# Finer output staging in a field-pair interaction kernel: a ring of 12 half tiles, and Strassen pairs stored in quarters

## The chip, the cores and the metric

One core of a Trainium2 chip runs the kernel. The metric is the device time of one execution in microseconds (us); the time of a kernel is the median of its runs.

## What is computed

For 16 fields of 256 numbers each and a batch of 2048, every pair of fields i < j has a 256x256 weight matrix and a bias row. For each of the 120 pairs the output is the first field's row times the weight, times the second field's row element by element, plus the bias, all in float32.

```python
row_idx, col_idx = np.triu_indices(NUM_FIELDS, k=1)
p = emb_inputs[:, row_idx]
q = emb_inputs[:, col_idx]
out = jnp.einsum('bpe,pef->bpf', p, weight) * q + bias
```

The inputs are laid out on the host with the embedding first, so that the core sees transposed fields, 2x2 blocks of each weight, and an output of (pair, embedding, batch).

## The kernel before

The batch is cut into two blocks of 1024 columns. Within a block the kernel goes through rows: a row is one first field i with all its pairs (i, j), from short rows to long ones. Each float32 operand is split into a high and a low part, and three matrix products (high-high, high-low, low-high) stand for one.

A *unit* is one pair of one block: two output chunks of 128 embedding numbers by 1024 batch columns, two tiles of 512 KB. A unit is made in one of two ways. A *plain* unit takes 24 matmuls of 512 columns. A *Strassen* unit treats weight and field as 2x2 blocks and takes seven block products, 21 matmuls, with sums of blocks in place of the eighth product. A *turn* is one plain unit, and in rows of at least five pairs, after one or two plain turns, one Strassen unit and one plain unit interleaved, 45 matmuls. There are 146 turns, 94 of them with a Strassen unit. The code is written out by hand for each engine, and semaphores order the engines among each other; every engine goes through its own list of instructions in order.

In a Strassen turn, TensorE (PE) issues `product` (L327) for the seven block products and `plain` (L317) for the quarters of the plain unit, alternately. The products lie in four banks of PSUM named `parts`, the plain unit in `sums`. VectorE (DVE) multiplies what is done by the second field and writes it to `staged` in SBUF: the four quarters of the Strassen pair are C11 (L685), C22 (L692), C12 (L701) and C21 (L704), and between them come the two tiles of the plain unit (`multiply`, L655). DVE also forms sums in PSUM (L680, L689) and the low parts of fields. PE's second product of a turn overwrites the bank of C12, so it waits for L701 of the turn before.

The bias is added in place. ScalarE (ACT) adds it to the plain unit's first tile (`add_bias`, L453) and to the Strassen pair's two tiles (`add_strassen_biases`, L461); GpSimd (POOL) adds it to the plain unit's second tile (L586). ACT also copies products (L442, L448) and rounds the high parts of weights (L390, L396, L402, L409) and of fields; GpSimd subtracts them for the low parts. SyncE (SP) issues weight loads (`load_weights` L247, `load_strassen_weights` L253) and all stores (L261 and L271) in program order, each behind a wait for its bias. ACT issues the field loads on its own DMA queue (L472, L478).

`staged` is a ring of six tiles of 1024 columns. Tiles are numbered in program order, four per Strassen turn and two per plain turn; in a Strassen turn the pair's tiles come first, top (C11 and C12) and bottom (C21 and C22), then the two plain ones. Before DVE writes a tile it waits until the tile six numbers earlier has been stored:

```python
def free_tile(o):
    if o >= STAGES:
        dve.wait_ge(stored[o % STAGES], 16 * (o // STAGES))
```

A Strassen tile is full only when its second half is multiplied near the end of the turn. Its bias stands in ACT's list of the next turn, behind `copy_p1`, `copy_p5` and a field load (`add_strassen_biases(turn.before)`; in a row's last turn at that turn's end), and its store in SP's list of the next turn, behind the weight loads and the store of the plain unit's second tile (`store_late`).

## Time and profile before

| | us |
|---|---|
| median of 3 runs | 1320.98 |
| lowest and highest run | 1319.36, 1328.62 |
| the profiled execution | 1323.83 |
| its span, first to last instruction | 1322.0 |

The profile is of one execution. An engine's busy time is the time in which it works on instructions; matmuls are pipelined and their ends are modelled. A wait is the idle time of an engine just before an instruction, put down to what ended it. "A<-B" in a tile name means that A is written from B. A DMA lands when its last part is in place.

### The profile page before, as it was taken

The page shows a single profiled execution, that of the slowest core. Times are in us where ns is not written, and L with a number is a line of the kernel's source. Part 1 is how long each engine was busy: PE and PEld are TensorE (multiplying, and loading weights), DVE is VectorE, ACT ScalarE, POOL GpSimd, SP SyncE. Part 2 cuts the span into 40 slices and gives each one's busy share as a digit, 9 for nine tenths or more (in the row PEclk, how much of TensorE's full clock was granted, in tenths as well). Part 3 has the DMA queues.
Part 4 walks back from the last instruction along what each step waited for, and adds up shares of the span by engine and source line. Part 5 has one row for each costly group of instructions (what it writes and reads, how often), then busy time and mean ns, then how long its engine had stood idle before and what let it go on. Part 6 is the DMA issues. An engine that isn't in the chain of part 4 may idle for free.

```text
span 1322.0 us, 16763 instructions
## 1 busy us (share of the span) xinstructions
PE 1275.8 (97%) x5498; PEld 1033.2 (78%) x5498; DVE 927.8 (70%) x1093; ACT 763.1 (58%) x1099; POOL 834.1 (63%) x954
## 2 busy tenths in 40 slices
PE   9999999999999999998899999999999999999987
PEld 7788778778877887776678888788887778788766
DVE  5688777768676766674466887777676767676745
ACT  4466656647655665664454666566566555656554
POOL 3566767666666666664544767676776667666753
PEclk9999999999999999998899999999999999999999
DMA  9867778677776677667778777777676767677775
GB/s 312 311 215 283 282 270 296 241 278 265 261 268 245 242 253 280 255 239 259 278 280 309 250 279 281 279 288 290 241 289 243 273 238 271 240 272 259 257 254 207
DMA packets 113430, 351.46 MB, mean 266 GB/s; under 512 B 12096, under 2 KB 12224, under 8 KB 113344
## 3 DMA queue, kind: packets, MB, share of 16 engines
q1 hardware_dynamic: 105184, 318.94, 66.1%
q10 hardware_dynamic: 8160, 31.46, 7.6%
q8 instruction: 44, 0.72, 0.2%
q14 instruction: 42, 0.34, 0.1%
HBM read 98.69 MB, written 251.66 MB: 265 GB/s over the span
## 4 chain that ended last, share of the span: by engine, by line
PE 61%; DMA 15%; DVE 10%; issue 6%; POOL 4%; ACT 3%; SPq 0%; POOLq 0%; DVEq 0%; ACTq 0%
PE sums L317 33%; PE parts L327 24%; DMA out<-staged 14%; DVE staged L655 5%; PE parts L317 4%; POOL staged L586 3%; ACT staged L461 2%; DMA w_raw<-wt 2%; DVE t_raw L638 1%; DVE t_split L620 1%; DVE staged L701 1%; POOL w_strassen L572 1%; DVE staged L704 1%; SPq L261 0%; DVE x_split L614 0%
## 5 line engine op out<-in xcount | busy, mean ns | idle before, releaser
L317 PE MATMUL sums<-x_split,w_plain 128*128 128x512 f32 x3264 | 812.2, 392 | 8.0 <-DVE staged L655 4.5
L317 PEld LDWEIGHTS sums<-x_split,w_plain 128*128 128x128 f32 x3264 | 614.0, 189 | 145.4 <-issue 13.9
L586 POOL TENSOR_SCALAR staged<-staged,biases 128x1024 f32<-128x1024 f32 x146 | 247.0, 1692 | 321.7 <-DVE staged L655 321.7
L655 DVE TENSOR_TENSOR staged<-sums,fields 128x1024 f32<-128x1024 f32 x272 | 331.4, 1220 | 136.4 <-DMA out<-staged 107.5
L327 PE MATMUL parts<-t_split,w_strassen 128*128 128x512 f32 x1128 | 324.3, 396 | 24.4 <-DVE staged L701 20.7
L327 PEld LDWEIGHTS parts<-t_split,w_strassen 128*128 128x128 f32 x1128 | 209.6, 189 | 83.3 <-issue 34.1
L453 ACT ACTIVATE staged<-staged,biases 128x1024 f32<-128x1024 f32 x146 | 168.1, 1152 | 126.0 <-DVE staged L655 120.6
L327 PE MATMUL parts<-x_split,w_strassen 128*128 128x512 f32 x846 | 237.6, 389 | 0.0
L461 ACT ACTIVATE staged<-staged,biases 128x1024 f32<-128x1024 f32 x188 | 205.9, 1146 | 0.0
L547 POOL TENSOR_TENSOR w_plain<-w_raw,w_plain 128x512 fp32r<-128x512 f32 x146 | 190.7, 1306 | 12.3 <-ACT w_plain L390 11.6
L327 PEld LDWEIGHTS parts<-x_split,w_strassen 128*128 128x128 f32 x846 | 158.8, 188 | 33.1
L572 POOL TENSOR_TENSOR w_strassen<-ws_raw,w_strassen 128x384 fp32r<-128x384 f32 x94 | 96.0, 1021 | 126.0 <-ACT w_strassen L409 125.9
L409 ACT CAST w_strassen<-ws_raw 128x384 fp32r<-128x384 f32 x94 | 48.4, 515 | 199.9 <-PE parts L327 199.9
L685 DVE TENSOR_TENSOR staged<-parts,fields 128x512 f32<-128x512 f32 x94 | 64.9, 691 | 116.6 <-PE parts L327 108.3
L402 ACT CAST w_strassen<-s_raw 128x384 fp32r<-128x384 f32 x94 | 48.4, 515 | 148.3 <-PE parts L327 131.1
L680 DVE TENSOR_TENSOR parts<-parts,p 128x512 f32<-128x512 f32 x94 | 65.5, 697 | 88.9 <-PE parts L327 88.8
L390 ACT CAST w_plain<-w_raw 128x512 fp32r<-128x512 f32 x146 | 90.2, 618 | 36.8 <-DMA w_raw<-wt 35.2
L578 POOL TENSOR_TENSOR w_strassen<-s_raw,w_strassen 128x384 fp32r<-128x384 f32 x94 | 95.7, 1018 | 14.3 <-ACT w_strassen L402 13.5
L614 DVE TENSOR_TENSOR x_split<-fields,x_split 128x1024 fp32r<-128x1024 f32 x60 | 75.3, 1266 | 6.6 <-ACT x_split L424 6.5
L692 DVE TENSOR_TENSOR staged<-parts,fields 128x512 f32<-128x512 f32 x94 | 65.0, 692 | 10.6 <-DVE parts L689 0.9
L689 DVE TENSOR_TENSOR parts<-parts,p 128x512 f32<-128x512 f32 x94 | 64.9, 691 | 2.2 <-PE parts L327 2.2
L701 DVE TENSOR_TENSOR staged<-parts,fields 128x512 f32<-128x512 f32 x94 | 63.9, 680 | 0.0
(27 smaller groups left out, 836.0 us busy)
## 6 DMA issues: line engine op xcount, KB each, us to landing
out<-staged SPq DMA_DIRECT2D x480, 512.0 KB, 4.6
w_raw<-wt SPq DMA_DIRECT2D x146, 256.0 KB, 4.4
fields<-xt ACTq DMA_DIRECT2D x30, 1024.0 KB, 7.6
ws_raw<-wt SPq DMA_DIRECT2D x94, 256.0 KB, 4.5
fields<-xt SPq DMA_DIRECT2D x3, 1024.0 KB, 10.6
fields<-xt SPq DMA_DIRECT2D x2, 512.0 KB, 5.7
biases<-bt SPq DMA_DIRECT2D x1, 120.0 KB, 10.1
```

The lines of the kernel that those rows point to most:

```text
L317: mm = pe.matmul(sums[:, m, tile(t)] if own else parts[:, TILES * m + t], w_plain[:, u.n % 2, w, PLAIN_BLOCK[m][c]], x_split[:, turn.row % ...
L327: mm = pe.matmul(parts[:, bank], w_strassen[:, w, weights], samples(x), start=(opens and w == HI and x == HI), stop=(closes and w == LO), ...
L390: nc.scalar.copy(w_plain[:, n % 2, HI], w_raw[:, n % 2]).then_inc(w_hi_ready, 1)
L453: nc.scalar.activation(staged[:, o % STAGES], staged[:, o % STAGES], ACTF.Identity, bias=biases[:, CHUNKS * u.pair:CHUNKS * u.pair + 1]).t ...
L461: nc.scalar.activation(staged[:, o % STAGES], staged[:, o % STAGES], ACTF.Identity, bias=biases[:, column:column + 1]).then_inc(s_biased, 1)
L547: nc.gpsimd.tensor_tensor(w_plain[:, n % 2, LO], w_raw[:, n % 2], w_plain[:, n % 2, HI].bitcast(F32), ALU.subtract).then_inc(w_lo_ready, 1)
L572: nc.gpsimd.tensor_tensor(w_strassen[:, LO, A12:S4 + 1], ws_raw[:, n % 2, A12:A21 + 1], w_strassen[:, HI, A12:S4 + 1].bitcast(F32), ALU.su ...
L578: nc.gpsimd.tensor_tensor(w_strassen[:, LO, S1:S3 + 1], s_raw[:], w_strassen[:, HI, S1:S3 + 1].bitcast(F32), ALU.subtract).then_inc(s123_l ...
L586: nc.gpsimd.tensor_scalar(staged[:, o % STAGES], staged[:, o % STAGES], 1.0, biases[:, column:column + 1], ALU.mult, ALU.add).then_inc(bia ...
L614: nc.vector.tensor_tensor(x_split[:, row % 2, LO, :, tile(t)], fields[:, slot_of(i), :, tile(t)], x_split[:, row % 2, HI, :, tile(t)].bitc ...
L655: nc.vector.tensor_tensor(staged[:, o % STAGES], done, fields[:, slot_of(u.j), m], ALU.mult).then_inc(multiplied, 1)
L701: nc.vector.tensor_tensor(staged[:, top, tile(1)], parts[:, C12_BANK], second(s, 0, 1), ALU.mult).then_inc(s_multiplied, 1)
```

## The change

The ring has 12 halves of 512 columns instead of six tiles of 1024, in the same space. A Strassen turn uses eight halves, numbered C11, C22, first plain tile (two halves), C12, C21, second plain tile (two halves), in the order in which DVE fills them; a plain turn uses four. Since a plain tile's two halves may have been held by two single ones, a table (`FREED_BY`) is made while the program is built: for each tile or half, which stores must have landed.

Each quarter of a Strassen pair has its own bias on ACT and its own store of 256 KB, with rows of 2 KB. C11 and C22 get their bias and store in their own turn, C12 and C21 in the next. The plain unit's tiles stay whole, with 512 KB stores, and the second one's bias stays on GpSimd. At the end of a row the biases of C12 and C21 move from the last turn into the first turn of the next row.

```diff
@@ -19,7 +19,7 @@
-STAGES = 6
+STAGES = 12
...
@@ -96,8 +96,8 @@
-            turn.tile = tile
-            tile += 4 if s else 2
+            turn.half = half
+            half += 8 if s else 4
...
@@ -156,6 +155,39 @@
     return not periods(turn.row) and turn.plain.n % 2 == 1
+
+
+C11, C22, C12, C21 = 0, 1, 4, 5
+PARTS = {C11: (0, 0), C22: (1, 1), C12: (0, 1), C21: (1, 0)}
+
+
+def plain_half(turn, m):
+    return turn.half + ((2, 6) if turn.strassen else (0, 2))[m]
+
+
+def stores_to(slot):
+
+    starts = [h for t in TURNS for h in [plain_half(t, 0), plain_half(t, 1)] +
+              ([t.half + part for part in PARTS] if t.strassen else [])]
+    return sum(h % STAGES == slot for h in starts)
+
+
+FREED_BY = {}
+
+
+def count_stores():
+    counts, holder = [0] * STAGES, [None] * STAGES
+    for t in TURNS:
+        plain = [(plain_half(t, m), 2) for m in range(CHUNKS)]
+        single = [(t.half + part, 1) for part in PARTS] if t.strassen else []
+        for h, length in sorted(plain + single):
+            FREED_BY[h] = sorted({holder[(h + k) % STAGES] for k in range(length)} - {None})
+            counts[h % STAGES] += 1
+            for k in range(length):
+                holder[(h + k) % STAGES] = (h % STAGES, counts[h % STAGES])
+
+
+count_stores()
 
...
@@ -223,6 +255,13 @@
 
+        def plain_stage(turn, m):
+            h = plain_half(turn, m) % STAGES
+            return staged[:, h:h + TILES].rearrange("p t b -> p (t b)")
+
+        def block_tile(blk, t):
+            return slice(COLS * blk + BANK * t, COLS * blk + BANK * (t + 1))
+
         def block_cols(blk):
@@ -256,20 +295,21 @@
             def store_plain(turn, m):
-                u, o = turn.plain, turn.tile + (2 if turn.strassen else 0) + m
+                u, h = turn.plain, plain_half(turn, m) % STAGES
                 sp.wait_ge(biased[m], u.n + 1)
-                sp.dma_start(out_cols[:, u.pair, m, block_cols(u.blk)], staged[:, o % STAGES]
-                             ).then_inc(stored[o % STAGES], 16)
+                sp.dma_start(out_cols[:, u.pair, m, block_cols(u.blk)], plain_stage(turn, m)).then_inc(stored[h], 16)
+
+            def store_part(turn, part, count):
+                u, h = turn.strassen, (turn.half + part) % STAGES
+                m, t = PARTS[part]
+                sp.wait_ge(s_biased, 4 * u.n + count)
+                sp.dma_start(out_cols[:, u.pair, m, block_tile(u.blk, t)], staged[:, h]).then_inc(stored[h], 16)
 
             def store_late(turn):
+                if turn.strassen:
+                    store_part(turn, C12, 3)
+                    store_part(turn, C21, 4)
                 store_plain(turn, 1)
-                u = turn.strassen
-                if u:
-                    for m in range(CHUNKS):
-                        o = turn.tile + m
-                        sp.wait_ge(s_biased, CHUNKS * u.n + m + 1)
-                        sp.dma_start(out_cols[:, u.pair, m, block_cols(u.blk)], staged[:, o % STAGES]
-                                     ).then_inc(stored[o % STAGES], 16)
 
@@ -291,10 +331,13 @@
                     store_late(turn.before)
+                if s:
+                    store_part(turn, C11, 1)
+                    store_part(turn, C22, 2)
                 store_plain(turn, 0)
             store_late(TURNS[-1])
-            for o in range(STAGES):
-                sp.wait_ge(stored[o], 16 * len(range(o, TILE_COUNT, STAGES)))
+            for h in range(STAGES):
+                sp.wait_ge(stored[h], 16 * stores_to(h))
 
@@ -448,18 +491,23 @@
             def add_bias(turn):
-                u, o = turn.plain, turn.tile + (2 if turn.strassen else 0)
+                u, tile_of = turn.plain, plain_stage(turn, 0)
+                column = CHUNKS * u.pair
                 act.wait_ge(multiplied, CHUNKS * u.n + 1)
-                nc.scalar.activation(staged[:, o % STAGES], staged[:, o % STAGES], ACTF.Identity,
-                                     bias=biases[:, CHUNKS * u.pair:CHUNKS * u.pair + 1]).then_inc(biased[0], 1)
-
-            def add_strassen_biases(turn):
-                s = turn.strassen
-                for m in range(CHUNKS):
-                    o, column = turn.tile + m, CHUNKS * s.pair + m
-                    act.wait_ge(s_multiplied, 4 * s.n + 3 + m)
-                    nc.scalar.activation(staged[:, o % STAGES], staged[:, o % STAGES], ACTF.Identity,
-                                         bias=biases[:, column:column + 1]).then_inc(s_biased, 1)
+                nc.scalar.activation(tile_of, tile_of, ACTF.Identity, bias=biases[:, column:column + 1]
+                                     ).then_inc(biased[0], 1)
+
+            def add_part_bias(turn, part, count):
+                s, h = turn.strassen, (turn.half + part) % STAGES
+                column = CHUNKS * s.pair + PARTS[part][0]
+                act.wait_ge(s_multiplied, 4 * s.n + count)
+                nc.scalar.activation(staged[:, h], staged[:, h], ACTF.Identity, bias=biases[:, column:column + 1]
+                                     ).then_inc(s_biased, 1)
+
+            def add_late_biases(turn):
+                if turn.strassen:
+                    add_part_bias(turn, C12, 3)
+                    add_part_bias(turn, C21, 4)
 
@@ -502,6 +550,8 @@
                     load_ahead(turn)
+                    if turn.before:
+                        add_late_biases(turn.before)
                     if rounds_next(turn):
@@ -520,8 +570,7 @@
                 load_ahead(turn)
-                if turn.period > 0:
-                    add_strassen_biases(turn.before)
+                add_late_biases(turn.before)
                 if s.n + 1 < len(STRASSEN):
@@ -534,11 +583,12 @@
                     round_row(turn.row + 1, 1)
+                add_part_bias(turn, C11, 1)
+                add_part_bias(turn, C22, 2)
                 if s.n + 1 < len(STRASSEN):
                     round_a12(s.n + 1)
                 add_bias(turn)
-                if turn.last:
-                    add_strassen_biases(turn)
+            add_late_biases(TURNS[-1])
 
...
@@ -641,22 +691,25 @@
 
-            def free_tile(o):
-                if o >= STAGES:
-                    dve.wait_ge(stored[o % STAGES], 16 * (o // STAGES))
+            def free_half(h):
+                for slot, count in FREED_BY[h]:
+                    dve.wait_ge(stored[slot], 16 * count)
 
             def multiply(turn, m):
-                u, o = turn.plain, turn.tile + (2 if turn.strassen else 0) + m
-                free_tile(o)
+                u = turn.plain
+                free_half(plain_half(turn, m))
                 dve.wait_ge(plain_done, CHUNKS * u.n + m + 1)
                 done = sums[:, m]
                 if borrows(turn):
                     done = parts[:, TILES * m:TILES * (m + 1)].rearrange("p t b -> p (t b)")
-                nc.vector.tensor_tensor(staged[:, o % STAGES], done, fields[:, slot_of(u.j), m], ALU.mult
+                nc.vector.tensor_tensor(plain_stage(turn, m), done, fields[:, slot_of(u.j), m], ALU.mult
                                         ).then_inc(multiplied, 1)
 
-            def second(u, m, t):
-                return fields[:, slot_of(u.j), m, tile(t)]
+            def multiply_part(turn, part, bank):
+                s, (m, t) = turn.strassen, PARTS[part]
+                free_half(turn.half + part)
+                nc.vector.tensor_tensor(staged[:, (turn.half + part) % STAGES], parts[:, bank],
+                                        fields[:, slot_of(s.j), m, tile(t)], ALU.mult).then_inc(s_multiplied, 1)
 
...
@@ -680,17 +732,13 @@
                     wait_second(dve, s)
-                    free_tile(turn.tile)
                     dve.wait_ge(side_done, 3 * s.n + 2)
-                    nc.vector.tensor_tensor(staged[:, top, tile(0)], parts[:, C11_BANK], second(s, 0, 0), ALU.mult
-                                            ).then_inc(s_multiplied, 1)
+                    multiply_part(turn, C11, C11_BANK)
 
                     dve.wait_ge(chain_done, 4 * s.n + 3)
                     nc.vector.tensor_tensor(parts[:, other], parts[:, chain], p5[:], ALU.add).then_inc(c22_added, 1)
-                    free_tile(turn.tile + 1)
                     dve.wait_ge(c22_added, s.n + 1)
-                    nc.vector.tensor_tensor(staged[:, bottom, tile(1)], parts[:, other], second(s, 1, 1), ALU.mult
-                                            ).then_inc(s_multiplied, 1)
+                    multiply_part(turn, C22, other)
                 wait_second(dve, u)
@@ -698,11 +746,9 @@
                     dve.wait_ge(side_done, 3 * s.n + 3)
-                    nc.vector.tensor_tensor(staged[:, top, tile(1)], parts[:, C12_BANK], second(s, 0, 1), ALU.mult
-                                            ).then_inc(s_multiplied, 1)
+                    multiply_part(turn, C12, C12_BANK)
                     dve.wait_ge(chain_done, 4 * s.n + 4)
-                    nc.vector.tensor_tensor(staged[:, bottom, tile(0)], parts[:, chain], second(s, 1, 0), ALU.mult
-                                            ).then_inc(s_multiplied, 1)
+                    multiply_part(turn, C21, chain)
                 if turn.first and periods(turn.row):
```

The order on DVE in a Strassen turn in the middle of a row, before, with the waits of each instruction; `stored_N` is the semaphore of ring place N, and `parts`, `sums` and `staged` are the buffers named above:

```order
L680 TENSOR_TENSOR parts<-parts,p 128x512 [waits chain_done,copied]
L685 TENSOR_TENSOR staged<-parts,fields 128x512 [waits side_done,stored_2,slot_landed_8]
L689 TENSOR_TENSOR parts<-parts,p 128x512 [waits chain_done]
L692 TENSOR_TENSOR staged<-parts,fields 128x512 [waits c22_added,stored_3]
L655 TENSOR_TENSOR staged<-sums,fields 128x1024 [waits plain_done,stored_4,slot_landed_7]
L701 TENSOR_TENSOR staged<-parts,fields 128x512 [waits side_done]
L704 TENSOR_TENSOR staged<-parts,fields 128x512 [waits chain_done]
L655 TENSOR_TENSOR staged<-sums,fields 128x1024 [waits plain_done,stored_5]
```

The same turn after:

```order
L732 TENSOR_TENSOR parts<-parts,p 128x512 [waits chain_done,copied]
L711 TENSOR_TENSOR staged<-parts,fields 128x512 [waits stored_4,side_done,slot_landed_8]
L739 TENSOR_TENSOR parts<-parts,p 128x512 [waits chain_done]
L711 TENSOR_TENSOR staged<-parts,fields 128x512 [waits stored_5,c22_added]
L705 TENSOR_TENSOR staged<-sums,fields 128x1024 [waits plain_done,stored_6,slot_landed_7]
L711 TENSOR_TENSOR staged<-parts,fields 128x512 [waits stored_8,side_done]
L711 TENSOR_TENSOR staged<-parts,fields 128x512 [waits stored_9,chain_done]
L705 TENSOR_TENSOR staged<-sums,fields 128x1024 [waits plain_done,stored_10]
```

Before, two quarters and the two plain tiles wait for a store each; after, all four quarters and both plain tiles do, and the places count halves.

SP's order in one such turn, before (`biased_1` is GpSimd's bias, `s_biased` the Strassen biases, `biased_0` the plain unit's first tile):

```order
L247 DMA w_raw<-wt 128x512 [waits w_lo_ready]
L253 DMA ws_raw<-wt 128x512 [waits a12_lo_ready]
L261 DMA out<-staged 128x1024 [waits biased_1]
L271 DMA out<-staged 128x1024 [waits s_biased] x2
L261 DMA out<-staged 128x1024 [waits biased_0]
```

SP's order in one such turn, after:

```order
L286 DMA w_raw<-wt 128x512 [waits w_lo_ready]
L292 DMA ws_raw<-wt 128x512 [waits a12_lo_ready]
L306 DMA out<-staged 128x512 [waits s_biased] x2
L300 DMA out<-staged 128x1024 [waits biased_1]
L306 DMA out<-staged 128x512 [waits s_biased] x2
L300 DMA out<-staged 128x1024 [waits biased_0]
```

The weight loads keep their place. The stores of the last turn's C12 and C21 come ahead of its second plain tile, and those of this turn's C11 and C22 ahead of its first plain tile.

ACT's order in one such turn, before (copies, biases, then casts of the next weights):

```order
L442 COPY parts<-parts 128x512 [waits s_multiplied,chain_done]
L448 COPY p<-parts 128x512 [waits c22_added,side_done]
L461 ACTIVATE staged<-staged,biases 128x1024 [waits s_multiplied] x2
L396 CAST w_strassen<-ws_raw 128x128 [waits chain_done,ws_landed_0]
L390 CAST w_plain<-w_raw 128x512 [waits plain_done,w_landed_1]
L402 CAST w_strassen<-s_raw 128x384 [waits chain_done,s_summed]
L409 CAST w_strassen<-ws_raw 128x384 [waits chain_done,s_summed]
L453 ACTIVATE staged<-staged,biases 128x1024 [waits multiplied]
```

ACT's order in one such turn, after:

```order
L485 COPY parts<-parts 128x512 [waits s_multiplied,chain_done]
L491 COPY p<-parts 128x512 [waits c22_added,side_done]
L504 ACTIVATE staged<-staged,biases 128x512 [waits s_multiplied] x2
L439 CAST w_strassen<-ws_raw 128x128 [waits chain_done,ws_landed_0]
L433 CAST w_plain<-w_raw 128x512 [waits plain_done,w_landed_1]
L445 CAST w_strassen<-s_raw 128x384 [waits chain_done,s_summed]
L504 ACTIVATE staged<-staged,biases 128x512 [waits s_multiplied] x2
L452 CAST w_strassen<-ws_raw 128x384 [waits chain_done,s_summed]
L497 ACTIVATE staged<-staged,biases 128x1024 [waits multiplied]
```

Two half biases stand where two whole ones stood, and two more stand ahead of the cast of the last weight blocks (L409 before, L452 after).

## Rows read from the trace of the kernel before

**Rows 1.** The page: busy time by engine, granted clock in 40 slices.

```profile
PE 1275.8 (97%) x5498; PEld 1033.2 (78%) x5498; DVE 927.8 (70%) x1093; ACT 763.1 (58%) x1099; POOL 834.1 (63%) x954
...
PEclk9999999999999999998899999999999999999999
```

**Rows 2.** Who waited for whom, PE: us in total, times, longest.

```profile
PE parts L327 <- DVE staged L701: 20.7, 13, 4.0
PE sums L317 <- DVE staged L655: 4.5, 5, 1.6
...
PE sums L317 <- issue: 2.3, 2, 1.6
```

**Rows 3.** Line L271, Strassen stores: who waited (us, times), and landing.

```profile
  DVE staged L655: 107.5, 77
...
DMA to landing us min/median/max: 3.5/5.2/9.9
```

**Rows 4.** Timeline around 600 us: start, us, instruction, idle time before.

```profile
594.61 1.37 SPq L271 DMA_DIRECT2D out<-staged  x2
...
603.27 1.23 DVE L655 TENSOR_TENSOR staged<-sums,fields 128x1024 f32<-128x1024 f32 x1 [4.06 <-DMA out<-staged]
604.42 0.68 DVE L701 TENSOR_TENSOR staged<-parts,fields 128x512 f32<-128x512 f32 x1
...
605.24 0.95 PE L327 MATMUL parts<-t_split,w_strassen 128*128 128x512 f32 x3 [2.82 <-DVE staged L701]
```

**Rows 5.** Windows, PE, slow stretches: window, length, busy, clock, DMA share, GB/s.

```profile
606.02:609.43 3.41, 3.41 (x10) 0.50 0.84 240
...
1281.86:1285.27 3.41, 3.41 (x8) 0.50 0.62 203
sum 17.06, PE 15.45; mean PE 3.86
```

**Rows 6.** Line L271 between 300 and 590 us: landing of its stores.

```profile
DMA to landing us min/median/max: 3.6/5.1/8.8
```

**Rows 7.** Line L271 between 600 and 660 us: landing of its stores.

```profile
DMA to landing us min/median/max: 7.7/8.7/9.9
```

**Rows 8.** The chain of work, in time: start, length, what.

```profile
32.06 5.44 PE sums L317 x24
```

**Rows 9.** Timeline of the last 22 us: the last biases and Strassen stores.

```profile
1313.35 2.17 ACT L461 ACTIVATE staged<-staged,biases 128x1024 f32<-128x1024 f32 x2
...
1315.04 1.12 POOL L586 TENSOR_SCALAR staged<-staged,biases 128x1024 f32<-128x1024 f32 x1 [9.07 <-DVE staged L655]
1316.56 1.26 SPq L271 DMA_DIRECT2D out<-staged  x2
```

**Rows 10.** The tile staged after 1316 us: landing of its three stores.

```profile
DMA to landing us min/median/max: 2.7/3.6/4.4
```

**Rows 11.** ACT by line: shapes, count | busy, mean ns | idle before.

```profile
L461 ACT ACTIVATE staged<-staged,biases 128x1024 f32<-128x1024 f32 x188 | 205.9, 1146 | 0.0
...
L436 ACT CAST t_split<-t_raw 128x512 fp32r<-128x512 f32 x88 | 50.5, 620 | 15.2 <-DVE t_raw L641 10.6 <-DVE t_raw L629 2.8 <-DVE t_raw L632 1.8
...
L409 ACT CAST w_strassen<-ws_raw 128x384 fp32r<-128x384 f32 x94 | 48.4, 515 | 199.9 <-PE parts L327 199.9
```

**Rows 12.** Windows, all engines busy; at the end clock, DMA share, GB/s.

```profile
614.00:617.00 3.00, 3.00 (x15) 2.44 (x13) 0.13 (x1) 0.51 (x1) 1.29 (x2) 1.00 1.03 421
605.00:619.00 14.00, 12.10 (x45) 9.54 (x45) 5.33 (x8) 5.57 (x9) 6.55 (x9) 0.88 0.78 263
300.00:500.00 200.00, 196.59 (x856) 159.45 (x855) 141.88 (x175) 121.94 (x181) 133.70 (x161) 1.00 0.73 260
603.30:605.50 2.20, 0.26 (x1) 0.29 (x2) 2.20 (x3) 0.97 (x1) 0.00 (x0) 1.00 0.11 45
```

**Rows 13.** DMA view of 885.5 to 886.5 us: packets and their sizes.

```profile
DMA packets 208, 0.39 MB, mean 385 GB/s; under 512 B 22, under 2 KB 22, under 8 KB 208
```

**Rows 14.** Who waited for whom between 600 and 664 us, PE.

```profile
PE parts L327 <- DVE staged L701: 12.4, 5, 3.4
```

More of the change, by code:

```diff
@@ L61, in __init__ @@
         self.period = None
-        self.tile = 0
+        self.half = 0
 FIRST_FACTORS = [FIELDS - 3, FIELDS - 2] + list(range(FIELDS - 4, -1, -1))
@@ L83, in all_turns @@
 def all_turns():
-    turns, plain, strassen, tile = [], 0, 0, 0
+    turns, plain, strassen, half = [], 0, 0, 0
     for row in range(BLOCKS * ROWS):
@@ L118 @@
 END_OF_ROW = {t.row: t for t in TURNS if t.last}
-TILE_COUNT = TURNS[-1].tile + (4 if TURNS[-1].strassen else 2)
 def slot_of(f):
@@ L182, in interaction_kernel @@
         biases = sbuf("biases", [P, PAIRS * CHUNKS], F32)
-        staged = sbuf("staged", [P, STAGES, COLS], F32)
+        staged = sbuf("staged", [P, STAGES, BANK], F32)
         p5 = sbuf("p5", [P, BANK], F32)
@@ L582, in add_bias @@
             def add_bias(turn):
-                u, o = turn.plain, turn.tile + (2 if turn.strassen else 0) + 1
+                u, tile_of = turn.plain, plain_stage(turn, 1)
                 column = CHUNKS * u.pair + 1
                 pool.wait_ge(multiplied, CHUNKS * (u.n + 1))
-                nc.gpsimd.tensor_scalar(staged[:, o % STAGES], staged[:, o % STAGES], 1.0,
-                                        biases[:, column:column + 1], ALU.mult, ALU.add).then_inc(biased[1], 1)
+                nc.gpsimd.tensor_scalar(tile_of, tile_of, 1.0, biases[:, column:column + 1], ALU.mult, ALU.add
+                                        ).then_inc(biased[1], 1)
             low_weights(0)
@@ L674, in _ @@
                 if s:
-                    top, bottom = turn.tile % STAGES, (turn.tile + 1) % STAGES
                     chain, other = R1 + s.n % 2, R1 + (s.n + 1) % 2
```

## The prediction

> **What bounds the kernel now.** I read the page's first two parts first: TensorE (PE) is busy for 97% of the span and its clock falls below full speed in two slices of forty [rows 1]. So the matmuls set the time, and a change that touches only staging, biases and stores can pay only where a matmul stands still or runs slowly. Next comes the view of who waited for whom, for PE alone: the two largest entries are waits for VectorE (DVE), 20.7 us in 13 waits for the multiplication at L701 and 4.5 us in 5 for the one at L655 [rows 2]. Why is DVE late there? The view of the Strassen stores (L271) says who waits for them: DVE at L655, 107.5 us in 77 waits [rows 3]. Most of that is hidden from PE, since 77 waits on DVE leave only 18 on PE.
>
> The timeline around 600 us shows one link complete [rows 4]. The two Strassen stores of a turn are issued from 594.61 on; L655 starts at 603.27, after 4.06 us of idle time that the landing of the first one ended, so that landing took 8.6 us. Then come L701 (604.42) and, after 2.82 us without a matmul, the second product of the next turn (605.24). Each such halt has a second price: in four stretches the granted clock is 0.50, the 1.2 GHz level instead of 2.4, right after a halt of this kind; PE is busy for 15.45 us in them [rows 5].
>
> **Part 1: the ring.** Before, the first tile of a turn's plain product takes the ring place of the previous turn's top Strassen tile. That tile gets its bias only in the turn under way, behind two copies on ScalarE (ACT), and its store is issued after the second plain tile's. In the turn shown that is at 594.61, and L655 wanted the place at 603.27 - 4.06 = 599.2: 4.6 us were allowed. The landing took 5.1 us as a median between 300 and 590 us, and 7.7 to 9.9 us between 600 and 660 [rows 6, 7]. So ordinarily DVE is a little late, which its own slack hides, and in the second stretch the wait reaches PE.
>
> Afterwards each tile takes the place of one at least a turn older. The shortest distance is the second plain tile's, which takes the place of the previous turn's first plain tile: that store is issued just after the turn's end and the place is wanted at the end of the next. A turn without halts is 45 matmuls; 24 of them take 5.44 us [rows 8], so it lasts 10.2 us and some 9.5 are allowed. All other places have 12 us or more by the same counting. Of the 188 Strassen stores the median landed in 5.2 us and the slowest in 9.9 [rows 3]. I therefore let all store waits of DVE go, and with them PE's 20.7 + 4.5 = 25.2 us. What is late next on DVE is the matmul it multiplies, which is as it should be.
>
> **Part 2: the clock.** The four stretches at 0.50 all follow a halt that goes. Work that took 15.45 us there needs half at the full clock: 7.7 us back.
>
> **Part 3: the end.** At the end a plain tile and two Strassen stores of 512 KB each are issued one after the other, the last two from 1316.56 on, and the last, at about 1317.0, lands 4.4 us later, at 1321.4 [rows 9, 10]. Afterwards two stores of 256 KB go out before the last plain tile, because their biases on ACT take about 0.6 us each after 1313.35 and are done near 1314.6, while the bias on GpSimd ends at 1315.04 + 1.12 = 1316.16. The plain store goes last, at 1316.2, with nothing left in front of it; the fastest of these three stores landed in 2.7 us. End: 1318.9 instead of 1321.4, so 2.5 us.
>
> **Part 4: ACT.** Two biases of 1146 ns become four of 128x512 per Strassen turn. No such bias is in the trace. The nearest rows are the cast of 128x512 at 620 ns and half of 1146, 573 ns; I take 620 [rows 11]. That is 4 x 0.62 - 2 x 1.146 = 0.19 us more per Strassen turn, or 18 us over 94 turns. They lie beside PE: two of the four now stand where ACT waits before the cast at L409, 199.9 us over 93 turns, 2.15 us each, and 1.24 us fit. The other two stand where 2.3 us stood, so the weight casts behind them come 1 us sooner. I price this at 0. Without that cover the cast L409, and GpSimd behind it, would come late (third rival).
>
> In the first plain turn of a row the last quarter biases are now behind the weight cast (0.6 us) instead of ahead of it; their stores have over a turn to land. 0 as well.
>
> **Part 5: the stores.** 188 stores of 512 KB become 376 of 256 KB with rows of 2 KB. A stretch of plain stores moves 421 GB/s at a DMA share of 1.03 [rows 12]; one of almost only weight loads (208 packets, 0.39 MB, so 2 KB each) moves 385 GB/s [rows 13]. A store of that size is not in the trace. The lower bound is no change; the upper one is that a half-size store occupies the engines as long as a full one (second rival). I take the weight loads' rate, the nearest row: 1.05 MB per Strassen turn cost 1.05/385 - 1.05/421 = 0.23 us more DMA time. In an ordinary stretch the DMA share is 0.73, so a turn of 10.2 us uses 7.5 and there is room. In the turns that also load a field (ACT queue, 1 MB) the share is 0.78 over 14 us, 10.9 us per turn [rows 12], against the 10.2 us that PE would need. There the transfers fall behind by 0.9 us per turn, and by the code's table of reloads five such turns follow each other at the end of the first block: up to 4.6 us. The ring's slack absorbs part; I charge 2 us.
>
> SP keeps its weight loads directly behind the first plain store, as the order shows, and its two more stores per turn are issued while it would wait for a bias: 0. DVE has six waits for stores per Strassen turn instead of four, all on semaphores that are long up: 0.
>
> The Trainium skill speaks against Part 5. "DMA: Bandwidth & Descriptors", section "Rules for kernel authors", asks for at least 1 MiB per DMA and for small ones to be joined, and its "Anatomy of one DMA" gives each about 2 us of fixed cost. By that, 188 more DMAs in a row would be an estimated 376 us; the stretch at 421 GB/s consists of 512 KB stores that follow each other with the engines full, so this trace overlaps that cost for such stores. Whether it does for 256 KB stores no run here shows yet.
>
> **Sum**, against the profiled execution (1323.83 us, span 1322.0): 25.2 + 7.7 + 2.5 - 2 = 33.4 us, hence 1290.4. The median of the runs shown is 2.85 us lower than this execution; the forecast for it is 1320.98 - 33.4 = 1287.6, rounded to 1288.
>
> **Rivals.**
> First: the stretch with the field loads stays bound by DMA. For it: 0.78 share while PE halts, and loads and stores mixed move only 263 GB/s. Against: between 603.3 and 605.5 the engines move almost nothing, a share of 0.11 [rows 12], so the bound is one store's latency and not yet the rate. Then PE's 12.4 us of waits in 600 to 664 us [rows 14] stay, and half of the busy time at 0.50 in the first three stretches, (15.45 - 3.41)/2 = 6.0 [rows 5]: the gain is 33.4 + 2 - 18.4 = 17.0, the time 1304.
>
> Second, the other side: a half-size store occupies the DMA engines as long as a 512 KB one, 524 KB / 421 GB/s = 1.25 us. Each Strassen turn then carries 2 x 1.25 = 2.5 us more, 7.5 + 2.5 = 10.0 us of transfers. If a share of 0.78 is what a turn can hold, the turn takes 12.8 instead of 10.2 us: 94 x 2.6 = 244 us, less the 35 gained, some 1530 us. It decides from the point where 10.2 x 0.78 = 8.0 us per turn is passed, 0.25 us per additional store; I expect 0.115. Against it: the 2 KB weight loads run at 385 GB/s. (The Trainium skill's fixed cost per DMA, on the page and in the section named above, would act in this way.)
>
> Third: the waits go, but another takes their place. DVE's multiplication of the second quarter (L692 before) now stands in front of ACT's cast L409, and GpSimd's last weight part follows that cast. If the second quarter came later than the last chain product, each Strassen turn could lose a few tenths: 0.3 x 94 = 28 us, leaving 1316. Against it: the 2.15 us of idle time before L409.
>
> The change does what it says by its own order of instructions, so that rival has nothing for it.
>
> **How the numbers follow.** Forecast 0.76, first rival 0.14, third 0.06, second 0.04. The range reaches up to the first rival, 1304. Downwards: no DMA charge (2), the 2.3 us that PE waits with no releaser named [rows 2], and up to 6 us, a guess, for halts too short for the view: some 10 us in all, 1277. A measurement of this kernel tells about 1% from no change, 13 us. Faster by over 1%: forecast and most of the first rival, 0.88. Within 1%: the third and the rest, 0.08. Slower: 0.04.
>
> **What would show it.** Right: DVE's waits for stores at its plain multiplications fall from 107.5 us to under 15, PE's waits for L701 and L655 to under 5, the two slices with 8 tenths of the clock are gone, and PE's busy share rises to 98%. Part 5 is wrong if the DMA share rises by over 0.04 beyond what the shorter span gives. The first rival shows as a store wait of DVE in the turns of the field loads only; the third as PE waiting for w_strassen from GpSimd. The forecast fails if PE stands still as long as before with DVE free, or if stores land later than a turn after their issue.

## The result, and the profile after

The changed kernel takes 1265.67 us (median of 4 runs, 1265.05 to 1268.97) against 1322.61 us before (4 runs): a ratio of 0.957, 95% interval 0.953 to 0.961. The forecast was 1288 in a range of 1277 to 1304. The direction was right and the gain, 57 us, was 1.7 times the 33 predicted, so the time lies below the range.

The page of the changed kernel, the lines that answer to [rows 1], and its DMA queue and stores (queue: packets, MB, share of 16 engines; stores: count, KB, us to landing):

```profile
PE 1251.9 (99%) x5498; PEld 1032.1 (82%) x5498; DVE 936.1 (74%) x1093; ACT 808.2 (64%) x1287; POOL 834.1 (66%) x954
...
PEclk9999999999999999999999999999999999999999
...
q1 hardware_dynamic: 132256, 318.95, 69.6%
...
out<-staged SPq DMA_DIRECT2D x292, 512.0 KB, 4.7
out<-staged SPq DMA_DIRECT2D x376, 256.0 KB, 3.4
```

The span is 1263.3 us. PE is busy for 99% of it, at the full clock in every slice. Its list of waits, answering to [rows 2], is complete in four lines:

```profile
PE parts L360 <- POOL w_plain L597: 2.6, 1, 2.6
PE parts L384 <- DVE t_split L714: 1.5, 1, 1.5
PE sums L360 <- DVE x_split L664: 0.9, 3, 0.4
PE parts L370 <- DVE parts L732: 0.4, 2, 0.2
```

PE no longer waits for a multiplication into `staged` (L705 and L711 now). DVE's list has no wait for a store left, where [rows 3] had 107.5 us; its longest waits before these two lines are for the matmuls that it multiplies:

```profile
DVE staged L711 <- PE parts L370: 113.8, 86, 1.7
...
DVE staged L705 <- PE sums L360: 64.0, 138, 1.8
```

The stores did not become quick. The view of the 256 KB stores (L306) gives the first of the next two lines, that of the 512 KB stores (L300) the second; the slowest land as late as those of [rows 3]:

```profile
DMA to landing us min/median/max: 2.2/3.4/9.7
```

```profile
DMA to landing us min/median/max: 2.6/4.7/10.7
```

Where did the time come from? The windows from PE's first matmul to its last, before and then after (length, busy, count, clock, DMA share, GB/s; after also with two stretches of the middle):

```profile
1.45:1313.60 1312.15, 1275.81 (x5498) 0.99 0.74 266
```

```profile
1.45:1257.50 1256.05, 1251.93 (x5498) 1.00 0.78 279
300.00:500.00 200.00, 200.00 (x884) 1.00 0.76 271
582.00:650.00 68.00, 68.00 (x300) 1.00 0.96 337
```

The span is 58.7 us shorter: 1312.15 - 1256.05 = 56.1 between PE's first and last matmul, and 2.6 after the last. Of the 56.1, PE's idle time gives 36.3 - 4.1 = 32.2 and its *busy* time 1275.8 - 1251.9 = 23.9, for the same 5498 matmuls. Most of that second number is what the prediction lacked. Between 300 and 500 us the changed kernel runs 884 matmuls and the kernel before 856 [rows 12], both at the full clock. By 5.44/24 = 0.227 us each [rows 8] the missing 28 are 6.3 us, while the row of before shows only 3.4 us idle: part of each halt is booked as busy time. A short halt of the kernel before shows how:

```profile
316.24 1.52 PE L317 MATMUL sums<-x_split,w_plain 128*128 128x512 f32 x6
...
318.02 0.93 PE L327 MATMUL parts<-t_split,w_strassen 128*128 128x512 f32 x3 [0.26 <-DVE t_split L620]
```

Six matmuls that start 0.227 us apart would make room for the next after 1.36 us, at 317.60. They are recorded with 1.52 us, because one matmul is recorded with 0.39 us and overlaps the next. The next starts at 318.02: PE loses 0.42 us, and the view of waits shows 0.26. A halt of under 0.16 us would not appear in it at all. The three matmuls behind the halt take 0.93 us, where 2 x 0.227 + 0.39 = 0.84 would be expected; that too is busy time.

### The profile page after: what moved, and what is told of

Same layout as the page of the kernel before. It is cut to its first block, busy times and chain, and to the rows that moved or that the text cites. A ratio compares the mean times of both kernels' runs of the same rounds, so it can differ in the third digit from the quotient of the medians.

```text
span 1263.3 us, 17363 instructions
## 1 busy us (share of the span) xinstructions
PE 1251.9 (99%) x5498; PEld 1032.1 (82%) x5498; DVE 936.1 (74%) x1093; ACT 808.2 (64%) x1287; POOL 834.1 (66%) x954
## 3 DMA queue, kind: packets, MB, share of 16 engines
q1 hardware_dynamic: 132256, 318.95, 69.6%
## 4 chain that ended last, share of the span: by engine, by line
PE 96%; DMA 1%; issue 1%; POOL 1%; SPq 0%; DVE 0%; ACT 0%; POOLq 0%; DVEq 0%
PE sums L360 57%; PE parts L370 35%; PE parts L360 4%; DMA w_raw<-wt 1%; DVE staged L705 0%; POOL staged L636 0%; SPq L295 0%; DVE x_split L664 0%; POOL w_plain L597 0%; POOLq L198 0%; SPq L321 0%; POOL w_strassen L628 0%; ACT x_split L467 0%; POOL w_strassen L622 0%; SPq L316 0%
## 5 line engine op out<-in xcount | busy, mean ns | idle before, releaser
L360 PE MATMUL sums<-x_split,w_plain 128*128 128x512 f32 x3264 | 803.5, 389 | 1.0 <-DVE x_split L664 0.9
L705 DVE TENSOR_TENSOR staged<-sums,fields 128x1024 f32<-128x1024 f32 x272 | 332.9, 1224 | 67.1 <-PE sums L360 64.0
L711 DVE TENSOR_TENSOR staged<-parts,fields 128x512 f32<-128x512 f32 x376 | 250.2, 686 | 119.6 <-PE parts L370 113.8
L370 PE MATMUL parts<-t_split,w_strassen 128*128 128x512 f32 x1128 | 317.0, 389 | 0.4 <-DVE parts L732 0.4
L504 ACT ACTIVATE staged<-staged,biases 128x512 f32<-128x512 f32 x376 | 261.3, 721 | 27.7 <-DVE staged L711 27.7
L497 ACT ACTIVATE staged<-staged,biases 128x1024 f32<-128x1024 f32 x146 | 167.9, 1150 | 55.0 <-DVE staged L705 50.4
L452 ACT CAST w_strassen<-ws_raw 128x384 fp32r<-128x384 f32 x94 | 48.5, 516 | 53.1 <-PE parts L370 53.1
L485 ACT COPY parts<-parts 128x512 f32<-128x512 f32 x94 | 53.7, 571 | 37.4 <-PE parts L370 37.2
L479 ACT CAST t_split<-t_raw 128x512 fp32r<-128x512 f32 x88 | 51.1, 621 | 21.7 <-DVE t_raw L691 16.5
```

The lines of the kernel that those rows point to most:

```text
L360: mm = pe.matmul(sums[:, m, tile(t)] if own else parts[:, TILES * m + t], w_plain[:, u.n % 2, w, PLAIN_BLOCK[m][c]], x_split[:, turn.row % ...
L370: mm = pe.matmul(parts[:, bank], w_strassen[:, w, weights], samples(x), start=(opens and w == HI and x == HI), stop=(closes and w == LO), ...
L497: nc.scalar.activation(tile_of, tile_of, ACTF.Identity, bias=biases[:, column:column + 1]).then_inc(biased[0], 1)
L504: nc.scalar.activation(staged[:, h], staged[:, h], ACTF.Identity, bias=biases[:, column:column + 1]).then_inc(s_biased, 1)
L705: nc.vector.tensor_tensor(plain_stage(turn, m), done, fields[:, slot_of(u.j), m], ALU.mult).then_inc(multiplied, 1)
L711: nc.vector.tensor_tensor(staged[:, (turn.half + part) % STAGES], parts[:, bank], fields[:, slot_of(s.j), m, tile(t)], ALU.mult).then_inc( ...
```

## The experiments

The theory after the result (A): the whole gain between PE's first and last matmul hangs on DVE's waits for stores, the part in the busy time and the small waits for t_split and L680 included. Its rival (B): the ring gives the named waits and the clock, and the rest comes from the biases' new places on ACT. Two further questions were the price of 256 KB stores and whether the size of the ring matters or the time that it allows a store. The times of all runs (the store waits are all waits of DVE for the landing of a store; before, 107.5 + 7.9 + 0.3 = 115.7 us):

| run | median us | ratio to before [95%] | DVE's store waits, us | matmuls in 300 to 500 us |
|---|---|---|---|---|
| e1_fields14_ring6 | 1318.00 | 0.998 [0.996, 1.000] | 97.2 | 861 |
| e2_fields14_ring8 | 1270.17 | 0.961 [0.959, 0.963] | none | 884 |
| e3_split_bias | 1320.13 | 0.999 [0.997, 1.001] | 100.5 | 859 |
| e9_split_bias_first | 1287.54 | 0.973 [0.970, 0.976] | 36.8 | 882 |
| e4_after_ring10 | 1268.24 | 0.959 [0.955, 0.962] | 9.9 | 884 |
| e5_after_ring8 | 1276.62 | 0.965 [0.963, 0.968] | 42.5 | 882 |
| e6_after_late | 1273.27 | 0.962 [0.960, 0.965] | 22.0 | 882 |
| e7_after_all256 | 1267.94 | 0.959 [0.957, 0.961] | none | 884 |
| e8_spread_first | 1264.57 | 0.953 [0.951, 0.956] | none | 884 |
| e10_after_again | 1267.18 | 0.955 [0.952, 0.958] | none | 884 |

### The ring alone: e1_fields14_ring6 and e2_fields14_ring8

Two more whole tiles take 8 KB in each partition of SBUF. Both runs free that space by leaving field 15 out: it is not loaded, and field 14 is read in its place, so their outputs differ from the reference while the count of matmuls and stores stays. The edit of the control on the kernel before, shortened, and the one line that the second run adds:

```diff
-SLOTS = FIELDS - 1
+SLOTS = FIELDS - 2
...
-    return max(f - 1, 0)
+    return min(max(f - 1, 0), SLOTS - 1)
...
-STAGES = 6
+STAGES = 8
```

> The kernel before, with field 15 left out: it is not loaded (two loads of 1 MB fewer), and wherever it is the second factor, field 14 is read in its place. This frees 8 KB per partition and is the control for the next run. Both theories: as before, 1315 to 1325 us, with DVE's store waits at L655 near 100 us and PE's start-to-start loss near 60 us.

> The control with a ring of eight whole tiles instead of six, nothing else: biases, 512 KB stores and their order as before. Each tile then takes the place of the same tile of two turns earlier. Theory A (all 57 us come from the waits for stores, and the small waits for t_split and for L680 hang on them too): 1263 to 1274 us, DVE's store waits under 10 us, PE's waits for t_split and L680 gone. Rival B (the ring gives only the named waits and the clock, some 35 us, and the rest comes from the biases' new places on ACT): 1280 to 1290 us, with the waits for t_split still there.

The windows of the control, then of the run with eight tiles:

```profile
1.45:1303.40 1301.95, 1269.92 (x5498) 0.99 0.74 267
300.00:500.00 200.00, 196.88 (x861) 1.00 0.72 259
```

```profile
1.45:1260.50 1259.05, 1253.58 (x5498) 1.00 0.76 276
300.00:500.00 200.00, 200.00 (x884) 1.00 0.73 267
```

The ring alone takes 1318.0 to 1270.2 us. PE's busy time falls by 16.3 us and its idle time by 26.6, with the same biases and the same 512 KB stores. PE's four waits for t_split at its Strassen products (0.9 us in the control) are gone; the one of 1.5 us at another line (L340) stays, as in every run. For the line that was L680, two waits of 0.4 us in all are left, of four with 1.1. Both times lie where A expected them, and B falls. Between the last matmul and the end it has 1268.9 - 1260.5 = 8.4 us, as before (1322.0 - 1313.6); so the ring does not give the 2.6 us at the end, which leaves the order and size of the last stores.

### The biases alone, then with the stores' order: e3_split_bias and e9_split_bias_first

```diff
-                if turn.period > 0:
-                    add_strassen_biases(turn.before)
+                add_late_biases(turn.before)
...
+                add_part_bias(turn, 0, 0, 1)
+                add_part_bias(turn, 1, 1, 2)
                 if s.n + 1 < len(STRASSEN):
                     round_a12(s.n + 1)
```

> The kernel before with the biases alone changed: each quarter of a Strassen pair has its own bias on ACT at the places of the changed kernel, but ring of six tiles, 512 KB stores and their order as before. Late biases are then 1.2 us long instead of 2.3, so each Strassen store can be issued up to about 1 us sooner. Theory A: DVE's store waits shrink by up to that per wait but stay, 1285 to 1312 us; waits for t_split shrink only with them. Rival B: PE's waits for t_split and L680 go although store waits stay, and some 20 us are gained without them.

No gain that can be told from none: both theories had expected one, A a time of 1285 to 1312 us. The timeline of one turn shows why (start, us, instruction):

```profile
301.29 1.34 ACT L460 ACTIVATE staged<-staged,biases 128x512 f32<-128x512 f32 x2
301.52 1.50 POOL L592 TENSOR_SCALAR staged<-staged,biases 128x1024 f32<-128x1024 f32 x1 [1.81 <-DVE staged L661]
303.04 0.34 SPq L261 DMA_DIRECT2D out<-staged  x1
303.43 1.42 SPq L271 DMA_DIRECT2D out<-staged  x2
```

ACT is sooner, but SP waits for GpSimd's bias at 303.0 and only then comes to the Strassen stores. The next run moves them ahead of that wait:

```diff
             def store_late(turn):
-                store_plain(turn, 1)
                 u = turn.strassen
                 if u:
...
+                store_plain(turn, 1)
```

> The run with split biases on the ring of six tiles, and in addition the two Strassen stores of 512 KB go ahead of the second plain tile's store, which waits for GpSimd. In the trace with split biases alone ACT was done with the first late half 0.7 us after 301.3 while its store went out at 303.4, behind the plain tile's at 303.0. Theory A: the Strassen stores go out about 1.3 us sooner and the wait of the first plain tile shrinks by that much; most of the 73 waits, 1.3 us in the mean, fall under DVE's slack, while the waits of 3 to 5 us in the turns with field loads stay at 2 to 4 us: 1295 to 1312 us. If a Strassen store's order did not matter: 1318 to 1322 us.

One turn of it:

```profile
296.41 1.34 ACT L460 ACTIVATE staged<-staged,biases 128x512 f32<-128x512 f32 x2
297.16 0.95 SPq L270 DMA_DIRECT2D out<-staged  x2
298.16 0.91 SPq L261 DMA_DIRECT2D out<-staged  x1
```

The store follows ACT's start by 0.75 us instead of 2.1, and the kernel gains 34 us on a ring of six whole tiles, more than the expected range allowed. The order of SP's waits was a large part of what made the ring late. The new order with whole biases was not run. What stays are 22 waits, with those of 3 to 4.4 us around the field loads.

### What the ring must allow: e4_after_ring10, e5_after_ring8, e6_after_late

```diff
-STAGES = 12
+STAGES = 10
```

> The changed kernel with 10 half places instead of 12. The second plain tile then takes the places of the previous turn's C12 and C21, whose stores go out some 2.5 us into the turn and whose places are wanted at its end, so 7.7 us are allowed; half-size stores land in 3.4 us as a median and 9.7 at most. Theory A (what counts is only whether the allowed time exceeds the landing): DVE's store waits under 10 us, in the turns with field loads alone, 1265 to 1272 us. Rival (the size of the ring itself counts): half way back to before, 1290 or more.

> The changed kernel with 8 half places, two thirds of the space that the kernel before has. Every place is taken over from the same quarter or tile of the turn before: 6 to 8.7 us are allowed, against medians of 3.4 (256 KB) and 4.7 us (512 KB). Theory A: store waits come back in the turns with field loads only, where landings of 8 to 10 us are seen; 1268 to 1290 us, still well under the kernel before although the ring is smaller. Rival (the size of the ring counts): 1320 us or slower.

For the third, both biases and both stores of C11 and C22 move ahead of those of C12:

```diff
             def add_late_biases(turn):
                 if turn.strassen:
+                    add_part_bias(turn, C11, 1)
+                    add_part_bias(turn, C22, 2)
                     add_part_bias(turn, C12, 3)
...
```

> The changed kernel with C11 and C22 also biased and stored in the next turn, ahead of C12 and C21; ring of 12 halves and 256 KB stores stay. C12 and C21 of a turn then take the places of the last turn's C11 and C22, whose stores go out about 2.6 us into the turn and are wanted at 8.7: 6 us are allowed. Theory A: waits in the turns with field loads, 1266 to 1280 us. Rival (early biases and stores of C11 and C22 carry the gain): 1300 us or more.

All three lie in A's ranges. Eight halves are two thirds of the space before, and still the kernel is 3.5% faster than before; here are DVE's store waits in that run (e5):

```profile
DVE staged L705 <- DMA out<-staged: 32.7, 32, 2.0
...
DVE staged L711 <- DMA out<-staged: 9.8, 8, 2.9
```

With 42.5 us of waits on DVE this run takes 11 us more than the changed kernel; with 36.8 us, e9 takes 22 us more. The sum of DVE's waits is therefore no price. What differs is how much reaches PE: its waits for DVE's multiplications into `staged` are 5.1 us here and 11.5 in e9, and e9 has two stretches at a granted clock of 0.50 in the turns with field loads (617.4 to 624.2 and 644.7 to 648.1 us), this run none there. The longest wait of DVE is 2.9 us here and 4.4 there; that the long ones are those that exceed DVE's slack is my reading, and no run varied their length alone. Nor was the ring of twelve halves run with the old order of biases and stores, so its parts, finer places, smaller stores and earlier issue, are not priced one by one.

### The price of half-size stores: e7_after_all256

```diff
-                sp.dma_start(out_cols[:, u.pair, m, block_cols(u.blk)], plain_stage(turn, m)).then_inc(stored[h], 16)
+                for t in range(TILES):
+                    sp.dma_start(out_cols[:, u.pair, m, block_tile(u.blk, t)], staged[:, h + t]
+                                 ).then_inc(stored[h + t], 16)
...
```

> The changed kernel with every plain tile's store also cut into two of 256 KB, 292 more DMAs, nothing else. It doubles the suspected price of half-size stores. If a half-size store costs 0.115 us more DMA time per piece as the weight loads' rate says, 34 us of DMA time are added, the DMA share rises by 0.02 to 0.03 and the time stays within 0.5%, 1262 to 1272 us. If each such store occupied the engines like a full one, 292 x 1.25 = 365 us of DMA time would be added and the kernel would be over 1500 us.

```profile
q1 hardware_dynamic: 174304, 318.97, 71.3%
...
out<-staged SPq DMA_DIRECT2D x960, 256.0 KB, 3.9
```

292 more DMAs raise the queue's time from 69.6% of 1263.3 (879.3 us) to 71.3% of the span of 1267.7 (903.9 us): 24.6 us, 0.084 us each, where 34 were expected, and nothing in the time that its interval tells from the changed kernel. The second rival, at 1.25 us each, is refuted. "DMA: Bandwidth & Descriptors" of the Trainium skill asks for at least 1 MiB per DMA for the most bandwidth (section "Rules for kernel authors") and gives a fixed cost of about 2 us per DMA (section "Anatomy of one DMA", which describes DMAs issued by GpSimd; these stores are issued by SP). If that cost came in series it would be an estimated 2 x 292 = 584 us here. This run shows nothing like it: its median is 2.3 us higher, within the intervals, so nearly all of any such cost lies beside other work.

### The wait that is left: e8_spread_first and e10_after_again

```diff
-                if turn is TURNS[PREPARE]:
+                if turn is TURNS[PREPARE - 1]:
                     sum_weights(0)
+                if turn is TURNS[PREPARE]:
                     low_a11(0)
                     low_s123(0)
+                if turn is TURNS[PREPARE + 1]:
                     low_a12(0)
...
```

> The changed kernel with the preparation of the first Strassen weights, which all stands in one plain turn on GpSimd and ACT, spread over three turns: the sums one turn sooner, the last part one turn later. In the changed kernel's trace PE's longest wait left is 2.6 us at 62 us, for GpSimd's low part of a plain weight behind this block. Theory: that wait goes, PE's start-to-start loss falls from 8 to about 5 us, 1261 to 1265 us. If GpSimd is late there for another reason, the wait stays and the time is that of the changed kernel.

> The changed kernel unchanged, on the same chip as the run with the spread preparation, so that the two can be compared: 1263 to 1269 us, no store wait of DVE.

The wait of 2.6 us at 62 us went, and a shorter one, for the low part of an earlier plain weight, came about a turn sooner, behind the sums that now stand there:

```profile
PE sums L360 <- POOL w_plain L598: 1.3, 2, 1.1
```

The median is 2.6 us lower than that of the changed kernel on the same chip (1264.57 against 1267.18), but the intervals of the two ratios overlap and so do the single times. In the profiles PE takes 1255.4 us from its first to its last matmul, and 1257.9 in e10: 2.5 us less, where about 3 were expected. That the kernel is faster is likely and not shown.

## Why the prediction was wrong in size

**Part 1, the ring.** The mechanism was right: all of DVE's store waits went, and e2 shows that the ring alone does it. The term was mis-sized. "I therefore let all store waits of DVE go, and with them PE's 20.7 + 4.5 = 25.2 us" took the price of a halt from the list of PE's waits. Measured, the halts were worth 46.7 us: 32.2 of idle time and 14.5 of busy time at the full clock.

The idle time has 7.0 us more than the term. Part of it is PE's waits for t_split and L680, which the prediction did not count; e2 shows that they hang on the same halts. The waits of 2.3 us with no releaser named, which stood only in the range, went too, but the control e1 has none, so for these it is not shown.

The busy time is the larger error. The list of waits shows what is left of a halt after the overlap of matmuls, and nothing of the shortest halts. A bound stood in the rows: 5498 matmuls at 5.44/24 us need 1246.2 us, and from the first to the last it was 1312.15. The low end of the range, with "up to 6 us, a guess, for halts too short for the view", should have come from there; PE lost 66 us, and the changed kernel loses 10. The Trainium skill warns of the measure that I used ("Trainium Kernel Development and Optimization", section "Performance Expectations"): matmul busy time tells badly how far a kernel is from its limit, because matmuls are pipelined. This case agrees: busy time fell by 23.9 us with no matmul less, 14.5 of it at the full clock, while weight loads stayed at 1033.2 and 1032.1 us.

**Part 2, the clock.** No stretch before the last matmul is at half clock any more. I had 7.7 us for the four stretches. The kernel before has a fifth, which I left out, with 3.41 us of busy time and so 1.7 us to give back:

```profile
63.30:66.71 3.41, 3.41 (x10) 0.50 0.59 224
```

That it is gone is chance, as far as the runs show. It follows PE's wait of 2.6 us at 62 us, which the changed kernel still has; e7, without a store wait, has such a stretch there too (64.57 to 67.98 us), and e1, with the old ring, has none. With it the clock gives 9.4 of the 23.9 us of busy time, which leaves the 14.5 above for halts. How much of these is overlap and how much slower matmuls behind a halt was not separated.

**Part 3, the end.** 2.5 us predicted, 2.6 measured, and in the order that was described: the plain store goes last, alone, and lands 2.7 us after its issue. The last stores of the changed kernel:

```profile
1257.95 1.03 SPq L306 DMA_DIRECT2D out<-staged  x2
...
1258.91 1.12 POOL L636 TENSOR_SCALAR staged<-staged,biases 128x1024 f32<-128x1024 f32 x1 [9.07 <-DVE staged L705]
1260.06 0.33 SPq L300 DMA_DIRECT2D out<-staged  x1
```

**Part 4, ACT.** A half bias takes 721 ns where I took 620. By the line below and [rows 11] the biases take 261.3 - 205.9 = 55.4 us more, and ACT's busy time, in which neighbours overlap, 45 more (763.1 to 808.2), not 18. It is hidden, as said; e3 shows that the new places alone bring nothing.

```profile
L504 ACT ACTIVATE staged<-staged,biases 128x512 f32<-128x512 f32 x376 | 261.3, 721 | 27.7 <-DVE staged L711 27.7
```

**Part 5 and the first rival.** I expected 22 us more DMA time; the queue went from 66.1% of 1322.0 (873.8 us) to 879.3, so 5.5. That difference is uncertain: e3 and e9 issue the same DMAs as the kernel before and show 65.2% of 1320.5 (861.0 us) and 66.7% of 1287.1 (858.5), so the price lies anywhere from 5 to 21 us. The 2 us of kernel time charged for it were not lost: between 582 and 650 us, with the field loads, the DMA engines run at a share of 0.96 and 337 GB/s and PE still does 300 matmuls in 68 us, 0.227 us each, which is full speed. The 263 GB/s of [rows 12] were not the rate of mixed loads and stores, as the rival had it, but the mean over bursts and the pauses between them.

**Second and third rival.** The second is refuted by e7. The third would have shown as PE waiting for w_strassen, and PE's complete list of waits in the changed kernel has none.

The terms together: 7.0 of idle and 14.5 of busy time at the halts, 1.7 of the clock, 2 of DMA and 0.1 at the end are the 25.3 us by which 33.4 fell short of 58.7.

## What to carry to other kernels

Before pricing halts of PE by the list of its waits, multiply the count of matmuls by the time from start to start in an undisturbed stretch and take that from the time between the first and the last matmul. The difference is the most that removing halts and slow stretches can win between them: here 66 us, where I had priced 25.2 + 7.7. For a staging ring, compare for each place the time from its store's issue to its next use with the slowest landing; here stores that go out sooner, not queued behind another engine's wait, gained 33 us on the old ring, and eight halves with the new order took less time and less space than the old ring of six tiles. When a share of DMA looks low next to halts, look at it in short windows before calling the mean a limit.

## What the runs showed that was not expected

With the biases already split, SP's order of waits was worth 33 us on the old ring (1320.1 against 1287.5), more than half of the gain. And the DMA engines held 0.96 for 68 us without one halt of PE in the view, although single stores then took up to 10.7 us to land. Last, PE's recorded busy time held 14.5 us lost at halts that the view of waits does not show.
